# A two-layer macaron block on one core: order of weight loads, place of conversions, number of transfers

## The edit

The up weights' high parts come in two transfers instead of three, except where the first is asked for ahead (units 2 to 10 of a ternary pass), which keeps three and gives the last one a semaphore of its own. At the end of each pass the last unit's down weights are asked for ahead of the next pass's (or the state-space layer's) up weights. At the end of a pass of kind A the last three conversions follow tiles 0, 2 and 4 instead of 0, 1 and 2.

```diff
+        last_nth, landed = {}, [0, 0]
+        for ps in passes[BEFORE_B:]:
+            for s in range(2, ps.n):
+                landed[(ps.v0 + s) % 2] += 1
+                last_nth[ps.no, s] = landed[(ps.v0 + s) % 2]
...
                 if second_before is None:
-                    w13_part(v, block, FIRST_W, w13_in)
+                    w13_part(v, block, slice(0, FIRST_W.stop), w13_in)
                 w13_part(v, block, LATER_W, w13_rest_in)
-                w13_part(v, block, LAST_W, w13_rest_in)
+                if second_before is not None:
+                    w13_part(v, block, LAST_W, w13_last_in)
...
-                    elif ps.no + 1 < len(passes):
-                        following = passes[ps.no + 1]
-                        if following.no == BEFORE_S:
-                            w13_load(S_UNIT, W13_BASE["S"])
-                            for b in range(-1, BLOCKS["S"]):
-                                w2_load(S_W2 + b, W2_BASE["S"] + b)
-                        w13_load(following.v0, W13_BASE[following.kind])
-                    if (ps.no, s) != (BEFORE_S - 1, ps.n - 1):
+                    else:
+                        w2_load(ps.w2_0 + s, W2_BASE[ps.kind] + s)
+                        if ps.no + 1 < len(passes):
+                            following = passes[ps.no + 1]
+                            if following.no == BEFORE_S:
+                                w13_load(S_UNIT, W13_BASE["S"])
+                                for b in range(BLOCKS["S"]):
+                                    w2_load(S_W2 + b, W2_BASE["S"] + b)
+                            w13_load(following.v0, W13_BASE[following.kind])
+                    if s + 1 < ps.n:
                         w2_load(ps.w2_0 + s, W2_BASE[ps.kind] + s)
...
-                pe.wait_ge(w13_rest_in[v % 2], 2 * nth(v - passes[1].v0, 2))
+                pe.wait_ge(w13_rest_in[v % 2], nth(v - passes[1].v0, 2))
...
                 if ps.kind == "B":
                     rest_wait(ps, s)
+                    if s > 1:
+                        pe.wait_ge(w13_last_in[(ps.v0 + s) % 2], 16 * last_nth[ps.no, s])
...
                     add_tile(ps, g, i, d)
-                    if following and m < 7:
+                    if following and k in (0, 2, 4):
                         convert(following, m)
                         m += 1
```

More of the change, by code:

```diff
@@ L344, in build @@
         w13_in = [sem(f"w13_in{i}") for i in range(2)]
-        w13_rest_in = [sem(f"w13_rest_in{i}") for i in range(2)]
+        w13_rest_in, w13_last_in = ([sem(f"w13_{what}_in{i}") for i in range(2)] for what in ("rest", "last"))
         w13_lo_in = [sem(f"w13_lo_in{i}") for i in range(2)]
```

## The computation

```python
x = x + 0.5 * L0_ffn(layernorm(x), W1, W2, W3)       # silu(x W1) * (x W3), fwht, W2; hidden 2048
x = x + L0_attn(layernorm(x), qkv, o_proj, gamma, beta)   # causal, its own norm and residual inside
x = x + 0.5 * L0_ffn(layernorm(x), W1, W2, W3)
x = x + 0.5 * L1_ffn(layernorm(x), gate_w, up_w, down_w, gate_s, up_s, down_s)  # ternary, hidden 1408
x = x + L1_attn(layernorm(x), B, C, D)               # tanh(x B) C + D x, 256 states
x = x + 0.5 * L1_ffn(layernorm(x), gate_w, up_w, down_w, gate_s, up_s, down_s)
```

## Baseline

| | |
|---|---|
| median of 3 runs | 1715.84 us (1714.82 to 1715.96) |
| the profiled execution | 1715.04 us, span 1713.2 us |
| TensorE matmuls | 1699.3 us busy (99%), 7705 of them |
| VectorE | 1155.5 us busy (67%) |
| ScalarE | 830.8 us busy (48%) |
| granted clock | 0.999 |
| transfers of weight parts | 187 of 512 KB, 93 of 896 KB, 93 of 256 KB, 93 of 128 KB |
| TensorE idle, 0 to 200 us | 5.05 us |
| TensorE idle, 200 to 1600 us | 3.34 us |
| TensorE idle, 1600 to 1713 us | 5.28 us |
| SyncE issues the four transfers ahead of the down weights from | 1412.89 us |

### One profiled run, no edit

How to read it: one execution, slowest core, us unless ns; L and a number is a source line. 1 busy time by engine, 2 the same in 40 slices (tenths; PEclk the granted TensorE clock), 3 DMA queues, 4 the chain that set the end, 5 groups by cost and what they waited for, 6 DMA issues and landing times.

```text
span 1713.2 us, 21644 instructions
## 1 busy us (share of the span) xinstructions
PE 1699.3 (99%) x7705; PEld 1400.7 (82%) x7705; DVE 1155.5 (67%) x1808; ACT 830.8 (48%) x1359; POOL 124.7 (7%) x185
## 2 busy tenths in 40 slices
PE   9999999999999999999999999999999999999998
PEld 7778888888888888888888888888887888888787
DVE  8878678677775555754446654447668869867866
ACT  5745444465575543434223343223556556655544
POOL 1000000000012220000000000000000144100001
PEclk9999999999999999999999999999999999999999
DMA  9785665699985000253445443444666663366765
GB/s 318 263 328 222 231 254 220 238 364 366 364 332 207 1 1 1 95 182 135 145 164 178 154 157 124 161 166 166 214 227 209 254 209 123 133 229 220 259 220 211
DMA packets 105548, 344.55 MB, mean 201 GB/s; under 512 B 11104, under 2 KB 33632, under 8 KB 100064
## 3 DMA queue, kind: packets, MB, share of 16 engines
q1 hardware_dynamic: 105440, 343.14, 55.3%
HBM read 261.83 MB, written 81.26 MB: 200 GB/s over the span
## 4 chain that ended last, share of the span: by engine, by line
PE 89%; DVE 4%; DMA 3%; SPq 2%; issue 1%; ACT 1%; ACTq 0%; DVEq 0%
PE psum L537 33%; PE psum L539 29%; PE psum L541 25%; PE psum L826 2%; DVE xc_lo L2011 1%; DMA w<-w_kept 1%; DMA mix_in_raw<-mix_raw 1%; DVE x L2044 1%; DMA x<-in_w2a 1%; SPq L677 1%; DMA flat<-in_w3a 0%; DVE w L2031 0%; SPq L553 0%; PE psum L1086 0%; DVE att_lo L1980 0%
## 5 line engine op out<-in xcount | busy, mean ns | idle before, releaser
L537 PE MATMUL psum<-xc_hi,w 128*128 128x512 f32 x1544 | 606.5, 393 | 2.5 <-ACT psum L1375 0.9
L539 PE MATMUL psum<-xc_lo,w 128*128 128x512 f32 x1544 | 602.0, 390 | 0.0
L541 PE MATMUL psum<-xc_hi,w 128*128 128x512 f32 x928 | 361.7, 390 | 0.0
L537 PEld LDWEIGHTS psum<-xc_hi,w 128*128 128x128 f32 x1544 | 290.0, 188 | 71.0 <-issue 8.2
L537 PE MATMUL psum<-w,hid 128*128 128x512 f32 x864 | 338.4, 392 | 2.6 <-ACT psum L1530 1.6
L539 PEld LDWEIGHTS psum<-xc_lo,w 128*128 128x128 f32 x1544 | 290.3, 188 | 58.4
L541 PE MATMUL psum<-w,hid 128*128 128x512 f32 x864 | 337.0, 390 | 0.0
L2044 DVE TENSOR_TENSOR x<-psum,x 128x512 f32<-128x512 f32 x256 | 173.3, 688 | 149.9 <-PE psum L541 149.7
L539 PE MATMUL psum<-w,hid 128*128 128x512 f32 x544 | 212.0, 390 | 0.0
L2068 DVE TENSOR_TENSOR hid<-sg,hid 128x512 fp32r<-128x512 f32 x216 | 147.3, 692 | 85.2 <-ACT hid L1396 83.2
L541 PEld LDWEIGHTS psum<-xc_hi,w 128*128 128x128 f32 x928 | 174.3, 188 | 36.4
(11 more groups left out here) (169 smaller groups left out, 2018.8 us busy)
## 6 DMA issues: line engine op xcount, KB each, us to landing
w<-w_kept SPq DMA_DIRECT2D x187, 512.0 KB, 7.3
w<-w_kept SPq DMA_DIRECT2D x93, 896.0 KB, 7.0
w_kept<-w SPq DMA_DIRECT2D x16, 1792.0 KB, 7.4
w<-w_kept SPq DMA_DIRECT2D x93, 256.0 KB, 3.8
w_kept<-prep SPq DMA_DIRECT2D x12, 1792.0 KB, 7.7
w<-w_kept SPq DMA_DIRECT2D x93, 128.0 KB, 3.9
w_kept<-w SPq DMA_DIRECT2D x16, 512.0 KB, 6.3
w_kept<-prep SPq DMA_DIRECT2D x12, 512.0 KB, 8.9
```

What stands on the lines that cost most here:

```text
L537: pe.matmul(out, a_hi, b_hi, start=start, stop=False, skip_group_check=onto)
L539: last = pe.matmul(out, a_hi, b_lo, start=False, stop=stop and zero == "a", skip_group_check=onto)
L541: last = pe.matmul(out, a_lo, b_hi, start=False, stop=stop, skip_group_check=onto)
```

## Forecast, written ahead of the run

The prediction took TensorE to bound the kernel. Its savings, 0.56 us (down weights) + 1.0 (conversions) + 0.3 (two transfers) = 1.9 us, 0.1%, gave 1714.0 us, range 1712.8 to 1715.9.

## On the chip

New time over old: 0.9974, so close to no change.

The changed kernel takes 1710.59 us (median of 14 runs, 1708.54 to 1715.33) where the kernel before, run beside it, takes 1715.22 us (14 runs, 1712.83 to 1717.56): 4.63 us less, a ratio of 0.9974 with a 95% interval of 0.9967 to 0.9981. The forecast was 1714.0 us, with a range of 1712.8 to 1715.9 us.

A forecast was written before the change was run, and what follows sets the result against it.

The forecast's parts named there:

- TensorE bounds the kernel, and only gaps of it can be won: Wherever the change acts: TensorE is busy 1699.3 of 1713.2 us, so only short gaps between matmul starts can be won.
- the down weights are late: End of the second ternary pass: TensorE waits for the last unit's block; asking for it earlier saves 0.56 us.
- the waits of about 1 us at the ends of the other ternary passes: Ends of ternary passes: TensorE's waits of about 1 us, on seeds by ScalarE, were to stay.
- the conversions: Ends of Strassen passes with a follower: spreading VectorE's conversions lets additions keep up, near 0.32 us at each of three, 1.0 us.
- the two transfers instead of three: Wait at 481.25 us on a low part: one high-part transfer less ahead of it saves 0.3 us of its 0.74.
- The slower side: Several pass ends or units: next units' weights pushed into waits of about 0.5 us, about 1719.5 us; over 0.2% slower, chance 0.04.

## Afterwards

### Why the prediction was wrong

The main cause of the 4.63 us is the down weights of the last unit: they were late at the ends of three ternary passes, not of one. Asked for ahead of the next pass's up weights, they save 2.77 us of TensorE's time (0.94, 0.64 and 1.19 us at the ends of passes 4, 5 and 6), and with GpSimd and VectorE kept apart in the state-space layer that order alone made the kernel 2.69 us faster (1712.62 against 1715.31 us, interval 1.4 to 4.6 us). The spread conversions give the second part: alone they made it 1.10 us faster (1714.61 against 1715.71 us). Together some 4 us; the interval of the change, 3.3 to 5.7 us, holds that, and the rest is not accounted for.

- **Right: TensorE bounds the kernel, and only gaps of it can be won.** The 7705 matmuls are the same; all that was won is distance between their starts.
- **Right, at the end of pass 5: the down weights are late.** Forecast 0.56 us, measured 0.64 us, because the start behind the gap was 0.08 us late as well.
- **Wrong, the step that failed: the waits of about 1 us at the ends of the other ternary passes hang on ScalarE's seeds and stay.** A seed is ScalarE's copy of `y` into the PSUM bank onto which TensorE then adds a down tile. The profile named one at the end of pass 4, because that of another tile ended at 1307.10 us, 0.14 us after the down weights had landed at 1306.96 us. With ScalarE's seed put ahead of its conversion, so that it was done 1.3 us before the matmul, the gaps stayed and the profile named the DMA (0.96 and 1.15 us of idle time). With the order of the transfers alone both gaps went. That is 0.94 + 1.19 = 2.13 us that the forecast put at nothing, most of the 2.7 us that it missed.
- **Mis-sized: the conversions.** The mechanism held, VectorE's additions came in time when spread. The forecast counted 0.32 us for each end from the two largest gaps (which by its own figures, 0.24 and 0.06, make 0.30); each gave 0.43 us, because the start behind the larger gap was late as well (953.39 us after 953.05 us, 0.34 us where the cadence is 0.23): 1.29 us, not 1.0 us.
- **Not shown: the two transfers instead of three.** The forecast gave them 0.3 us in pass 1, of a wait of TensorE at 481 us. The gaps there move by over 1 us from one execution to the next: the one at 481 us was 0.58 us of idle time in the kernel before and 2.07 us in a kernel that differs only in the conversions. The two transfers alone took 1718.55 us, and the profiled execution holds the loss in the state-space layer (below), so this time says nothing on pass 1; and they shortened the very gaps at the passes' ends that the new order removes. What they bring beside the new order was not isolated; with all three parts the kernel is 2.5 us under the order alone, both kept apart (1710.08 and 1712.62 us), of which the conversions explain 1.1 to 1.3 us; whether the other 1.2 to 1.4 us are the transfers' is open.
- **The slower side came from elsewhere.** The forecast feared late weights of the next units, and none came. What did threaten is the state-space layer. With the wait at the end of pass 5 gone, GpSimd's first multiply starts about 0.55 us sooner against VectorE, behind the second of VectorE's additions instead of the third, and in some executions the two engines then take turns. VectorE's six instructions take 4.4 us more. TensorE loses 6.7 us: a wait of 4.3 us (4.2 us by the distance of starts), in which its granted clock falls from 2.4 to 1.2 GHz, and 2.5 us because the matmuls behind it start about 0.43 us apart instead of 0.23. With the order alone that made a slower kernel, 1718.49 us, of a change that had removed 2.77 us of waits; letting GpSimd wait until VectorE's additions and subtractions were done turned it into 1712.62 us. The changed kernel has the loss in its profiled execution, the slowest of 14 at 1715.33 us, and the narrow gain of the median from keeping the engines apart (1710.59 to 1710.08 us) says that most of its executions don't. Why the changed kernel escapes it more often than the order alone does, with the same start of 0.19 us after the second addition, stays open. The earlier start may not be needed for it either: with ScalarE's seed put first, which keeps the wait at the end of pass 5, five of twelve executions took 1719.73 to 1722.35 us, and one of 35 of the kernel before took 1722.00 us; no trace shows what they lost.
- **The range was too narrow at the low end.** It rested on one trace, on the releasers as named, and on sizes to a tenth of a microsecond. In the traces of two other kernels with the old order of the transfers, the gaps at the ends of passes 4, 5 and 6 were together 0.8 and 1.2 us longer than in that one.

### What to carry to other kernels

When an instruction waits for several semaphores, check a named releaser against the code: does this tile need that one? Here the named seed belonged to another tile, and the landing of a transfer 0.14 us earlier was the true wait; all the waits that share it are won together. In a queue that is served in order, the last load of a stage goes ahead of the first of the next, even if the gain looks small. An idle stretch of TensorE can cost more than its length: here 4.2 us of waiting took another 2.5 us through the lower clock. And a change that shifts engines by half a microsecond can make two of them meet elsewhere: look at several executions, and if the times fall into two groups, compare durations of the same instructions before judging the change.

### What the runs showed of the hardware

- VectorE's additions and subtractions of two SBUF operands (128x512 float32, 0.68 us) and GpSimd's multiply (1.29 us alone) disturb each other. If GpSimd lost, its multiply took 3.50 to 4.05 us and VectorE's four additions 2.49 us; if they took turns, single VectorE instructions took 1.75 to 1.79 us and GpSimd's 1.27 to 1.65 us. The same kernel's time falls into two groups: the order alone gave 1710.84 us once (GpSimd held, by its trace) and 1716.36 to 1719.38 us twelve times (not traced); with GpSimd made to wait, eleven runs lay between 1710.76 and 1714.70 us. The Trainium skill, page "SBUF — State Buffer", section "SBUF: two separate sides", says that the pair of ports shared by VectorE and GpSimd is an exclusive lock: of a VectorE instruction with two SBUF inputs and a GpSimd instruction that reads SBUF, whichever starts first holds it for the whole instruction while the other is blocked. The 1.79 us agree (0.68 us of work after a wait of 1.1 us). The 3.50 us do not quite: GpSimd's multiply is recorded from 1437.47 us on and VectorE's fourth addition only from 1437.94 us, yet that addition and the two subtractions after it kept their 0.68 us and the multiply waited for all of them. So the one that waits may wait through several later instructions of the other.
- In the trace of the changed kernel, TensorE's granted clock was 1.00 while it worked up to 1437 us; it stood idle for 4.3 us, in which the clock fell to 0.50 (1.2 GHz), worked at that level from 1441.67 us on, and had 1.00 again by 1448 us. At the lower level matmuls of 512 columns started 0.43 us apart, at the upper 0.23 us. The trace of the two transfers alone shows the same at the same place; the six other traces, which have no such wait, keep 1.00 there.
- What counts of the down weights is when they are asked for, not how long they take to land: the last unit's 512 KB took 7.4 to 8.4 us to land behind the up weights of the next pass (nine transfers, in the kernel before and with the seed first and the conversions alone), and 7.9 to 9.7 us when asked for ahead of them (twelve transfers, in the four kernels with the new order). The order gave them a start some 10 us sooner relative to TensorE, not a shorter transfer.
